# Attention values in natural layout, evicted by ScalarE alone, with value products on 64 rows

**Profiler page.** The page is one execution under the profiler, slowest core; times in us unless marked ns, Lnnn a source line. Parts: engine busy times, 40 slices in busy tenths (PEclk is TensorE's granted clock), DMA queues, the critical chain, the costliest instruction groups (busy, mean ns, idle before and its releaser), DMA issues.

```text
span 5125.6 us, 171182 instructions
## 1 busy us (share of the span) xinstructions
PE 4526.3 (88%) x69572; PEld 3564.6 (70%) x69572; DVE 3809.7 (74%) x9225; ACT 2137.2 (42%) x3774; POOL 987.9 (19%) x1285
## 2 busy tenths in 40 slices
PE   7999789899988999898889999999899999996777
PEld 6777577777766777676667777777677777775555
DVE  7888777776777777776677777777777777777798
ACT  3333344444444444444444444444444444441232
POOL 3444111111111111111111111111111111103565
PEclk9999899998999999999999999999999999996788
DMA  2222211111111111111111111111111111114542
GB/s 63 65 65 69 57 44 44 44 44 44 44 50 47 44 44 44 44 44 44 50 47 44 44 44 44 44 44 50 47 44 44 44 44 44 44 36 108 133 110 70
DMA packets 401601, 271.86 MB, mean 53 GB/s; under 512 B 20125, under 2 KB 382869, under 8 KB 400885
## 3 DMA queue, kind: packets, MB, share of 16 engines
q1 hardware_dynamic: 380405, 194.26, 14.3%
q10 hardware_dynamic: 20480, 67.13, 5.6%
HBM read 133.40 MB, written 60.82 MB: 38 GB/s over the span
## 4 chain that ended last, share of the span: by engine, by line
PE 60%; DVE 15%; issue 11%; ACT 9%; DMA 2%; POOL 1%; ACTq 1%; SPq 1%; DVEq 0%; POOLq 0%
PE ps L535 12%; PE ps L587 7%; PE ps L612 7%; PE ps L599 6%; PE ps L571 5%; PE ps L485 5%; PE ps L517 4%; DVE Vd L1066 3%; ACT qf L828 3%; PE ps L551 3%; PE ps L459 2%; PE ps L430 2%; ACT kT L838 2%; PE ps L463 1%; PE ps L408 1%
## 5 line engine op out<-in xcount | busy, mean ns | idle before, releaser
L1108 DVE TENSOR_REDUCE mx<-ps 128x8 f32<-128x512 f32 x640 | 438.6, 685 | 548.5 <-PE ps L587 499.4
L535 PE MATMUL ps<-QA,RA 128*128 128x32 bf16 x8192 | 681.2, 178 | 77.2 <-ACT kT L838 28.5
L1369 POOL TENSOR_SCALAR rstd<-mv 128x4 f32<-128x4 f32 x384 | 99.3, 259 | 3357.4 <-DVE mv L1016 3335.5
L535 PEld LDWEIGHTS ps<-QA,RA 128*128 128x128 bf16 x8192 | 631.6, 97 | 118.9 <-issue 36.7
L896 ACT ACTIVATE PT<-ps 128x512 f32<-128x512 f32 x640 | 381.5, 596 | 777.2 <-PE ps L599 777.2
L535 PE MATMUL ps<-QA,RB 128*128 128x32 bf16 x8192 | 674.9, 178 | 12.8 <-issue 12.8
L535 PE MATMUL ps<-QC,RC 128*128 128x32 bf16 x8192 | 674.6, 178 | 1.5 <-issue 1.5
L535 PEld LDWEIGHTS ps<-QA,RB 128*128 128x128 bf16 x8192 | 634.2, 97 | 12.9 <-issue 11.6
L535 PEld LDWEIGHTS ps<-QC,RC 128*128 128x128 bf16 x8192 | 631.6, 97 | 2.6 <-issue 2.6
L1112 DVE TENSOR_TENSOR S<-ps,mx 128x512 f32<-128x512 f32 x640 | 442.5, 691 | 21.9
L612 PE MATMUL ps<-Vd,PT 128*64 128x66 f32 (+1 forms) x10240 | 445.4, 231 | 7.0 <-DVE osb L1125 2.7
(11 more groups left out here) (177 smaller groups left out, 9455.2 us busy)
## 6 DMA issues: line engine op xcount, KB each, us to landing
xs<-a_scr SPq DMA_DIRECT2D x80, 512.0 KB, 6.7
xr<-a_scr SPq DMA_DIRECT2D x80, 512.0 KB, 6.9
a_scr<-xr SPq DMA_DIRECT2D x64, 512.0 KB, 3.3
QC<-QA ACTq DMA_DIRECT2D x64, 256.0 KB, 3.7
QA<-QA ACTq DMA_DIRECT2D x64, 256.0 KB, 3.4
QC<-kE ACTq DMA_DIRECT2D x64, 256.0 KB, 3.6
QA<-kE ACTq DMA_DIRECT2D x64, 256.0 KB, 5.2
Vd<-t_scr SPq DMA_DIRECT2D x32, 512.0 KB, 6.9
```

The source lines that it names most:

```text
L535: last = nc.tensor.matmul(dst, r[:, hp, 2 * (WIN - 1 - t):2 * (2 * WIN - 1 - t)], q[:, hp // 2, hp % 2, t, :], start=i == 0, stop=i == 2, ...
L1108: own.made(nc.vector.tensor_reduce(mx[:, n % 2, :], bank, AX_X, ALU.max))
```

**Starting point.**

| what | value |
|---|---|
| median of 3 runs | 5128.93 us (5102.15 to 5129.75) |
| profiled execution | 5127.41 us, span 5125.6 us |
| granted TensorE clock, mean | 0.93 |
| TensorE matmul busy | 4526.3 us, 88% |
| TensorE weight load busy | 3564.6 us, 70% |
| VectorE busy | 3809.7 us, 74% |
| ScalarE busy | 2137.2 us, 42% |
| GpSimd busy | 987.9 us, 19% |
| chain that ended last | TensorE 60%, VectorE 15%, issue 11%, ScalarE 9% |

**Reference program.**

```python
# windowed attention of the first block
attn = jnp.einsum('bhwqd,bhwkd->bhwqk', q, k) * scale
attn = jax.nn.softmax(attn, axis=-1)
out = jnp.einsum('bhwqk,bhwkd->bhwqd', attn, v)
...
# each of the four layers: 8 heads, DKEY 32, windows of 64
rel_k = (pos @ Wrel.T).reshape(2 * WIN - 1, HEADS, DKEY).transpose(1, 0, 2)
content = jnp.einsum('bhwtd,bhwsd->bhwts', q + rcb[None, :, None, None, :], k) * DKEY ** (-0.5)
rel_logits = jnp.einsum('bhwtd,hpd->bhwtp', q + rpb[None, :, None, None, :], rel_k)
attn = jax.nn.softmax(content + _rel_shift(rel_logits), axis=-1)
out = jnp.einsum('bhwts,bhwsd->bhwtd', attn, v)
out = out.transpose(0, 2, 3, 1, 4).reshape(b, n, HD)
return out @ Wout.T + bout
```

**Patch.** Values are stored as they come out of the projection: tokens on partitions, then window pair, head and value, with a column of ones for each head and no zeros. One ScalarE activation evicts a whole bank; VectorE has no part in it, and one semaphore replaces two. The score columns are put in the order head, segment, key, and the two windows on a bank's partitions are now four apart instead of neighbours, so that after the transpose the keys of a window stand on the 64 partitions on which its values are stored. The value product becomes four products for each pair of windows instead of two, each on 64 rows and for one head. The eviction of queries for the relative logits orders windows to match. In the routed block, two temporaries move to an array of their own.

```diff
-        Vd = sb("Vd", [P, NW, HP, 2 * VC])
+        Vd = sb("Vd", [P, NT, H, VC])
...
+        spare = sb("spare", [P, 2, NT, C])
...
-        def set_v(eng, ops, v, d, n):
-
-            ops.memset(v[:, :, :, :], 0.0).then_inc(vd_set, 1)
-            eng.wait_ge(vd_set, n + 1)
-            for h2 in range(2):
-                last = ops.memset(v[WIN * h2:WIN * (h2 + 1), :, :, (d + 1) * h2 + d:(d + 1) * (h2 + 1)], 1.0)
-            last.then_inc(vd_set, 1)
+        def set_v(ops, v, d):
+
+            ops.memset(v[:, :, :, d:d + 1], 1.0).then_inc(vd_set, 1)
...
-        def v_views(lt, k, w2, h2):
+        def v_views(lt, k):
 
             v, d = (Vc, DC) if lt is None else (Vd, DH)
-            src = ps[k % 4][WIN * w2:WIN * (w2 + 1), 0:4 * HP * d].rearrange("p (j h a d) -> p j h a d", j=2, h=2, d=d)
-            return v[WIN * h2:WIN * (h2 + 1), 4 * k + w2:4 * k + 4:2, :, (d + 1) * h2:(d + 1) * h2 + d], src[:, :, h2]
+            src = ps[k % 4][:, 0:2 * H * d].rearrange("p (n h d) -> p (n h) d", n=2, d=d)
+            return v[:, 2 * k:2 * k + 2, :, :].rearrange("p n h v -> p (n h) v")[:, :, 0:d], src
...
                 if k == NB:
-                    pe.wait_ge(v_act.sem, v_act.at(it, NW // 4))
-                    pe.wait_ge(v_dve.sem, v_dve.at(it, NW // 4))
+                    pe.wait_ge(v_taken.sem, v_taken.at(it, NW // 4))
...
+        def segment(b, mw, g):
+            return 2 * TPB * b + TPB * g + mw
...
-            for j in range(TPB):
-                wp = b * TPB + j
-                src = relT[hp % 2][:, 2 * wp:2 * wp + 2, :].rearrange("p w t -> p (w t)")
-
-                dst = ps[1 + n % 3][:, j * P:(j + 1) * P].rearrange("p (h s) -> p s h", h=2)
-                nc.tensor.matmul(dst, src, ident[:], start=j == 0, stop=False, is_transpose=True, skip_group_check=True)
+            for mw in range(4):
+                w = 2 * (b * TPB + mw)
+                src = relT[hp % 2][:, w:w + 2, :].rearrange("p w t -> p (w t)")
+                dst = ps[1 + n % 3][:, :].rearrange("p (h x s) -> p x s h", h=2, s=WIN)[:, mw]
+                nc.tensor.matmul(dst, src, ident[:], start=mw == 0, stop=False, is_transpose=True, skip_group_check=True)
...
-                        w = 2 * (b * TPB + j) + w2
+                        w = segment(b, mw, g)
...
-                        ins = nc.tensor.matmul(ps[1 + m % 3][WIN * w2:WIN * (w2 + 1), j * P + WIN * h:j * P + WIN * (h + 1)],
+                        ins = nc.tensor.matmul(ps[1 + m % 3][WIN * g:WIN * (g + 1), WIN * (4 * h + mw):WIN * (4 * h + mw + 1)],
...
-            v, cols = (Vc, 2 * VCC) if lt is None else (Vd, 2 * VC)
+            apart(pe)
+            v, cols = (Vc, VCC) if lt is None else (Vd, VC)
             for j in range(TPB):
-                for w2 in range(2):
-                    w = 2 * (b * TPB + j) + w2
-                    last = nc.tensor.matmul(
-                        ps[6 + n % 2][WIN * w2:WIN * (w2 + 1), j * P:j * P + cols],
-                        PT[:, n % 2, j * P + WIN * w2:j * P + WIN * (w2 + 1)], v[:, w, hp, :],
-                        start=True, stop=True, skip_group_check=True)
+                for h in range(2):
+                    for w2 in range(2):
+                        r = slice(WIN * w2, WIN * (w2 + 1))
+                        a = (2 * h + j % 2) * P + WIN * (j // 2)
+                        last = nc.tensor.matmul(ps[6 + n % 2][r, j * P + h * cols:j * P + (h + 1) * cols],
+                                                PT[r, n % 2, a:a + WIN], v[r, b * TPB + j, 2 * hp + h, :],
+                                                start=True, stop=True, skip_group_check=True)
...
-                    part = ps[2 * (k % 2)][:, :].rearrange("p (w t) -> p t w", t=WIN)
-                    dst = qr[c].rearrange("p (t w) -> p t w", w=NW)[:, :, b * BLK // WIN:(b + 1) * BLK // WIN]
+                    part = ps[2 * (k % 2)][:, :].rearrange("p (g x t) -> p t x g", g=2, t=WIN)
+                    dst = qr[c].rearrange("p (t x g) -> p t x g", g=2, t=WIN)[:, :, TPB * b:TPB * (b + 1), :]
...
-                for h2 in range(2):
-                    dst, src = v_views(lt, k, 0, h2)
-                    last = nc.scalar.activation(dst, src, ACT.Copy)
-                last.then_inc(v_act.sem, 1)
+                dst, src = v_views(lt, k)
+                nc.scalar.activation(dst, src, ACT.Copy).then_inc(v_taken.sem, 1)
...
-            if job == "V":
-                dve.wait_ge(v_ready.sem, v_ready.at(it, k + 1))
-                for h2 in range(2):
-                    dst, src = v_views(lt, k, 1, h2)
-                    last = nc.vector.tensor_copy(dst, src)
-                last.then_inc(v_dve.sem, 1)
```

More of the change, by code:

```diff
@@ L159, in build @@
         kT = sb("kT", [P, CH, PTOK])
-        Vd = sb("Vd", [P, NW, HP, 2 * VC])
-        Vc = Vd[:, :, :, :].rearrange("p w a v -> p (w a v)")[:, 0:NW * HP * 2 * VCC]\
-            .rearrange("p (w a v) -> p w a v", w=NW, v=2 * VCC)
+        Vd = sb("Vd", [P, NT, H, VC])
+        Vc = Vd[:, :, :, :].rearrange("p n h v -> p (n h v)")[:, 0:NT * H * VCC]\
+            .rearrange("p (n h v) -> p n h v", n=NT, v=VCC)
+        spare = sb("spare", [P, 2, NT, C])
         QA = sb("QA", [P, CH, 2, WIN, NW], BF16)
@@ L202, in flat @@
             return t[:, :, :, :, :].rearrange("p c a t w -> p (c a t w)").bitcast(F32)
-        vroom = Vd[:, :, :, :].rearrange("p a b c -> p (a b c)")[:, 0:4 * NT * C].rearrange("p (i n c) -> p i n c", i=4, c=C)
+        vroom = Vd[:, :, :, :].rearrange("p a b c -> p (a b c)")[:, 0:2 * NT * C].rearrange("p (i n c) -> p i n c", i=2, c=C)
         xm = [xs, xr]
         tm = [vroom[:, q] for q in range(2)]
-        t2 = [vroom[:, 2 + q] for q in range(2)]
+        t2 = [spare[:, q] for q in range(2)]
         un = [xn, xn2]
@@ L261, in build @@
         v_ready = signal("v_ready", NW // 4)
-        v_act = signal("v_act", NW // 4)
-        v_dve = signal("v_dve", NW // 4)
+        v_taken = signal("v_taken", NW // 4)
         parts_ready = signal("parts_ready", 2 * CH)
@@ L441, in pe_start @@
                 if k >= 4:
-                    pe.wait_ge(v_act.sem, v_act.at(it, k - 3))
-                    pe.wait_ge(v_dve.sem, v_dve.at(it, k - 3))
+                    pe.wait_ge(v_taken.sem, v_taken.at(it, k - 3))
                 w, cols = (wvc, 2 * HP * DC) if lt is None else (wv, 2 * HP * DH)
@@ L547, in pe_conv_scores @@
             apart(pe)
-            for j in range(TPB):
-                for w2 in range(2):
-                    w = 2 * (b * TPB + j) + w2
-                    last = nc.tensor.matmul(bank[WIN * w2:WIN * (w2 + 1), j * P:(j + 1) * P],
+            for mw in range(4):
+                for g in range(2):
+                    w = segment(b, mw, g)
+                    last = nc.tensor.matmul(bank[WIN * g:WIN * (g + 1), :].rearrange("p (h x s) -> p h x s", h=2, s=WIN)[:, :, mw, :],
                                             qf[:, 0, w * WIN:(w + 1) * WIN], kc[hp % 2][:, :, w * WIN:(w + 1) * WIN],
-                                            start=j == 0, stop=True, skip_group_check=True)
+                                            start=mw == 0, stop=True, skip_group_check=True)
             last.then_inc(s_ready.sem, 1)
@@ L579, in pe_scores @@
                 pe.wait_ge(half_ready.sem, half_ready.at(lt, n + 1))
-            for j in range(TPB):
-                for w2 in range(2):
+            for mw in range(4):
+                for g in range(2):
                     for m, h in halves:
                         hp, b = divmod(m, NB)
-                        w = 2 * (b * TPB + j) + w2
+                        w = segment(b, mw, g)
                         r = slice(DH * (2 * (hp % 2) + h), DH * (2 * (hp % 2) + h + 1))
                         c = hp // 2
-                        ins = nc.tensor.matmul(ps[1 + m % 3][WIN * w2:WIN * (w2 + 1), j * P + WIN * h:j * P + WIN * (h + 1)],
+                        ins = nc.tensor.matmul(ps[1 + m % 3][WIN * g:WIN * (g + 1), WIN * (4 * h + mw):WIN * (4 * h + mw + 1)],
                                                qf[r, c, w * WIN:(w + 1) * WIN], kT[r, c, w * WIN:(w + 1) * WIN],
                                                start=False, stop=True, skip_group_check=True)
-                        if (j, w2) == (TPB - 1, 1):
+                        if (mw, g) == (3, 1):
                             ins.then_inc(s_ready.sem if h else half_ready.sem, 1)
@@ L763, in _ @@
             pe.wait_ge(const_in, 16 * N_CONST)
-            pe.wait_ge(vd_set, 2)
+            pe.wait_ge(vd_set, 1)
             pe.wait_ge(x_in.sem, 32)
@@ L784, in _ @@
                 pe.wait_ge(relk_taken, 1)
-                pe.wait_ge(vd_set, 4)
+                pe.wait_ge(vd_set, 2)
                 for job, k in START:
@@ L923, in _ @@
             act.wait_ge(const_in, 16 * N_CONST)
-            act.wait_ge(vd_set, 2)
+            act.wait_ge(vd_set, 1)
             act.wait_ge(first_set, 2)
@@ L941, in _ @@
             if layers:
```

(12 more changed lines are left out.)

**Estimate beforehand.** Between image pairs, VectorE and ScalarE rather than TensorE were taken to set the order of work. 5129 - 103 (VectorE's relief) - 10 (convolution pairs, memsets) + 10 (doubled value products) gave about 5025 us, range 4950 to 5105.

**Effect.** New time over old: 1.0274, so slower.

The changed kernel takes 5262.68 us (median of 4 runs, 5242.03 to 5279.96) against 5126.78 us of the kernel before (now with a fourth run, 5102.15 to 5129.75): 1.0274 times as long, 95% interval 1.0224 to 1.0324. It is 136 us slower.

A forecast was written before the change was run, and what follows sets the result against it.

The forecast's parts named there:

- 32 value records cost about 0.70 us: Attention steps: doubling value records from 16 (0.69 us) adds at most 0.02 us a step, 10 us over 640 steps.
- The way to be slower: Value products: 64-row tiles don't overlap, each record keeps some 30 ns, 190 us over 640 steps, about 5215 us; chance 0.10.
- VectorE's relief, 3.2 us a pair: Between image pairs: taking value-eviction copies off VectorE shortens TensorE's waits, 3.2 us a pair, 103 us over 32 attention pairs.
- ScalarE was not loaded further: Value evictions: ScalarE needs one full-bank copy in place of two halves, so its load doesn't rise.
- The first block and the smaller memsets, 10 us: Outside the attention pairs: the eight convolution pairs and the smaller memsets give about 10 us.

**Why the prediction was wrong.**

**The main cause.** The forecast was 5025 us, 4950 to 5105; measured were 5262.7 us. The change made the kernel 136 us slower because it doubled the value products from 8 to 16 in a step and left them on two places of the TensorE array, a place being a group of rows together with a group of output partitions. Such a product (two records) came every 58 to 59 ns, on 128, 64 or 32 rows and with 17 to 66 columns, so the group of value products of one step grew from 0.618 to 1.053 us, in 640 steps 278 us at the full clock. With one product for both heads (half the number, each with twice the columns, the second head's probabilities left out) the kernel took 4973.0 us, 290 us less than the changed one and 3% less than the one before.

**The step that failed: 32 value records cost about 0.70 us, as "tiles on different rows evidently overlap in loading".** It was read from the score products, of which 32 records take 0.69 us on 32-row tiles. The measured group took 1.12 us: the 0.02 us a step that the forecast allowed were 0.435 us, and its term of 10 us was 278 us. The scores are quick because their products take turns on four places of the array (two groups of rows, each with two groups of output partitions). The change puts lower rows only to lower output partitions and upper rows only to upper ones: two places, as many as before, when all 128 rows went to two groups of output partitions. With the second head sent to the other output partitions, and nothing else changed, 32 records took 0.67 us, and the kernel fell from 5382.7 to 5106.2 us. Three other differences between the groups were tried one by one. With the two row halves in separate banks the group stayed at 1.12 us, and so it did with 32 rows in place of 64. In the kernel before, score products reordered so that neighbours differ in rows and output partitions at once stayed at 0.69 us. The trace of before could have told it: where one head alone is left to score, on two places, 16 records take 0.68 us.

The Trainium skill, page "TensorEngine Tiling (Array Packing)", section "Key Properties", says that different tiles can load weights and multiply in parallel. The run with four places agrees (0.67 us for 32 records, against 1.12 us on two). The same page of the Trainium skill, section "Theoretical Speedup", gives up to 2x for a small dimension of at most 64; here 64 rows in place of 128 gave none while the number of different places in use stayed at two.

**The way to be slower.** It was named: tiles of 64 rows don't overlap, "each record keeps some 30 ns", 0.3 us more a step, 5215 us, with a chance of 0.10. The record kept 29.1 ns (0.903 us over 31 starts) against 31.0 ns before, and 16 more of them cost 0.435 us, not 0.3; the forecast's own 30 ns times 16 would have been 0.48 us. Its reason, the height of the tiles, was wrong, as the four places show with 64 rows. Its chance was too small for a term that rested on one comparison between two groups that differ in rows, banks, output partitions and columns at once.

**VectorE's relief, 3.2 us a pair.** The forecast let TensorE's wait of 1.94 us for a value eviction vanish, and half of ScalarE's wait of 3.82 us come back; that is 3.85 us, and why it took 3.2 us it doesn't say. The mechanism was right and the term too small. The stretches between pairs became 6.7 us shorter (2058.0 to 1850.5 us over 31), 207.5 us in place of 103. Of this 149.5 us, 4.8 us a pair, are idle time of TensorE that is gone (269.1 to 119.6 us). The other 58 us are TensorE busy for less time, and up to 40 us of them are the clock: the time at its lower level fell there by 80.2 us, of which half is lost. In the whole run TensorE's 87.4 us of idle time before the query product became 3.8 us, and ScalarE's wait for the depthwise step before the ReLU fell from 123.3 to 4.8 us. ScalarE was not loaded further, as said: 2074.6 us busy after 2137.2.

**The first block and the smaller memsets, 10 us.** They gave at most about 2 us: with half the products the first attention stretch of the layers began at 585.0 us, before at 587.2 us.

**The clock, not in the sum.** The 278 us of longer value groups less the 207.5 us between pairs are 71 us of the 130 that the span grew by; most of the rest goes with the clock. In the 32 attention stretches TensorE ran at the lower of its two levels (1.2 and 2.4 GHz) for 298.7 us before, 450.0 us after, and 415.8 us with half the products. At half speed half of that time is lost, so after the change up to 76 us more than before, and up to 10 us more ahead of the layers (61.9 to 82.9 us at the lower level). These are upper estimates, as TensorE isn't the limit in all of that time. Most of the time at the lower level falls in the first 30 us of a stretch (389 of the 450 us), where the steps fill: in the first 24 us TensorE sits idle 2.1 us on average before and 2.7 us after. Why it is longer after the change isn't shown, and idle time alone doesn't tell it: with products on 32 rows it was idle 2.8 us there, and the lower level lasted 698.0 us. With half the products the stretches between pairs became 221 us shorter, but the attention stretches 68 us longer, of which up to 59 us by the same estimate are the clock.

**What to carry to other kernels.**

When small products are packed on the array, count the different places (a group of rows with a group of output partitions) that neighbouring products use, and not only the size of each: here four places gave twice the rate of two, and on two neither fewer rows (128, 64, 32) nor fewer columns (66 down to 17) made a product cheaper. A split that doubles the products must double the places in use, by alternating the output partitions as well as the rows; even then it only comes out even (0.60 us a group with four places, 0.62 us in the kernel before). In the run with four places, different row groups that write the same output partitions stood in different banks; whether that is needed wasn't tried. When a rate is borrowed from another group of the same trace, list every way in which the two groups differ, and look for a place where one of them differs alone.

**What the runs showed of the hardware.**

- An fp32 product with 64 stationary columns came every 58 to 59 ns on two places: on 128 rows with 66 or 34 moving columns, on 64 rows with 66, 34, 33 or 17, on 32 rows with 64, 33 or 17. On four places two came in that time. With 128 moving columns, as in the scores of the first block, it came every 109 ns on two places, 1.09 us for 16 records (kernel before, row below), so columns do count from somewhere above 66. The Trainium skill, page "TensorE: Matmul & The Clock Gate", section "Step-by-step: what each phase is for", says that the time of a weight load goes with the number of stationary columns and not with the rows. The traces agree as far as the rate is the same 58 to 59 ns on 128, 64 and 32 rows; that the loads set this rate isn't shown.

```profile
172.39 1.09 PE L551 MATMUL ps<-work,qf 128*64 128x128 f32 x16
```

- Neighbours on different rows are not enough for a higher rate: in the changed kernel the row groups differ from product to product, and a product comes every 58 to 59 ns, as it does where all are on the same rows (the kernel before). The Trainium skill, page "TensorE: Matmul & The Clock Gate", section "The mechanism", has weight loads overlap products in flight only when the row groups differ; here differing row groups alone gave no higher rate.
- With value products on 32 rows in place of 64, the same number of records and the same 1.12 us a group, the kernel was 120 us slower (5382.9 against 5262.7 us). The mean granted clock was 0.899 against 0.923, and the time at the lower level within attention 698.0 us against 450.0 us. What makes the clock stay low there wasn't tried.
